# Blank products on TensorE between projection and attention, and an earlier place for the lifted row

**Profile.** One profiled execution on the slowest core, in us unless ns is written; L12 is line 12 of the kernel. 1 busy time (PEld: TensorE's weight loads), 2 busy tenths in 40 slices (PEclk: granted clock), 3 DMA queues, 4 the chain that ended last, 5 costly groups with the idle time before them and its releaser, 6 DMA issues. The chain is left out here.

```text
span 1930.1 us, 32190 instructions
## 1 busy us (share of the span) xinstructions
PE 1792.5 (93%) x11318; PEld 1087.1 (56%) x11318; DVE 1140.8 (59%) x1428; ACT 977.0 (51%) x1894; POOL 776.9 (40%) x1086
## 2 busy tenths in 40 slices
PE   6878999999999999999999775999999999999996
PEld 5733333333333333333333464888888888888885
DVE  5578778787877868778787465333333333333336
ACT  6614566666666666566666771333333333333334
POOL 5643325354343544434443631333333333333324
PEclk9979999999999999999999996999999999999998
DMA  6656256383563825639233472226244562536343
GB/s 199 206 118 123 77 123 146 98 165 107 107 153 88 183 90 111 142 88 179 95 102 102 178 287 76 67 69 205 69 141 136 201 205 69 186 84 201 90 111 93
DMA packets 115010, 254.32 MB, mean 132 GB/s; under 512 B 13454, under 2 KB 64532, under 8 KB 110740
## 3 DMA queue, kind: packets, MB, share of 16 engines
q1 hardware_dynamic: 92140, 205.70, 37.9%
q0 software_dynamic: 22720, 46.58, 10.0%
HBM read 167.17 MB, written 85.07 MB: 131 GB/s over the span
## 5 line engine op out<-in xcount | busy, mean ns | idle before, releaser
L834 ACT ACTIVATE at_probs<-at_ps_s 128x512 f32<-128x512 f32 (+3 forms) x1280 | 595.9, 536 | 378.7 <-PE at_ps_s L779 216.0
L859 DVE TENSOR_REDUCE at_mx<-at_ps_m 128x2 f32<-128x1024 f32 (+3 forms) x640 | 658.8, 1062 | 151.0 <-PE at_ps_m L735 84.9
L1427 PE MATMUL mx_ps_xz<-w_buf,mx_h_hi 128*128 x1420 | 454.4, 401 | 2.6 <-DVE mx_h_lo L1563 2.6
L779 PE MATMUL at_ps_s<-at_q,at_k 108*128 108x512 bf16 (+3 forms) x1280 | 372.9, 359 | 24.9 <-DVE at_q L877 15.3
L735 PE MATMUL at_ps_m<-at_k,at_q 96*128 96x512 bf16 (+3 forms) x1280 | 364.0, 357 | 22.9 <-DVE at_mx L859 15.2
L797 PE MATMUL at_ps_o<-at_probs,at_v 128*32 128x512 f32 (+3 forms) x2560 | 305.6, 550 | 3.4 <-ACT at_o_t L842 1.2
L779 PEld LDWEIGHTS at_ps_s<-at_q,at_k 108*128 108x128 bf16 x1280 | 107.8, 98 | 352.8 <-ACT at_probs L834 241.3
L1427 PEld LDWEIGHTS mx_ps_xz<-w_buf,mx_h_hi 128*128 128x128 f32 x1420 | 258.1, 189 | 55.5 <-issue 3.2
L1427 PE MATMUL mx_ps_xz<-w_buf,mx_h_lo 128*128 x710 | 283.1, 399 | 0.0
L1582 DVE TENSOR_TENSOR mx_a_lo<-mx_ps_ho,mx_a_hi 128x512 fp32r<-128x512 f32 x71 | 49.1, 692 | 316.7 <-ACT mx_a_hi L1544 316.7
L735 PEld LDWEIGHTS at_ps_m<-at_k,at_q 96*128 96x128 bf16 x1280 | 115.6, 100 | 129.4 <-DVE at_mx L859 40.7
(11 more groups left out here) (207 smaller groups left out, 2373.5 us busy)
## 6 DMA issues: line engine op xcount, KB each, us to landing
wexp<-ex_out SPq DMA_DIRECT2D x96, 512.0 KB, 2.9
w_buf<-wexp SPq DMA_DIRECT2D x32, 1536.0 KB, 12.7
ex_raw<-win_t SPq DMA_DIRECT2D x80, 256.0 KB, 7.3
ex_taps<-taps_t SPq DMA_DIRECT2D x64, 256.0 KB, 5.3
qk_parts<-pj_part SPq DMA_DIRECT2D x32, 384.0 KB, 3.0
at_q<-qk_parts SPq DMA_DIRECT2D x42, 256.0 KB, 9.9
at_k<-qk_parts SPq DMA_DIRECT2D x42, 256.0 KB, 10.3
sb_res<-x SPq DMA_DIRECT2D x8, 512.0 KB, 7.3
```

The costliest lines, as they stand in the source:

```text
L779: ins = pe.matmul(ps_s[:, s % S_BANKS, 0:width], kb[b][0:S_ROWS, h, u * P:(u + 1) * P], qb[b][0:S_ROWS, h, q0:q0 + width], start=True, sto ...
L834: act.activation(probs[:, unit % 2, h, 0:width], ps_s[:, s % S_BANKS, 0:width], ACT.Exp, scale=SCORE_SCALE).then_inc(exped, 1)
L859: dve.tensor_reduce(mx[:, q % 2, qt, 2 * pair:2 * pair + 2, ch], ps_m[:, slot, :, 0:width], AX.X, ALU.max).then_inc(slot_read, 1)
L1427: ins = pe.matmul(out, a[:, h[0], h[1]], z, start=first and k == 0, stop=last and k == 2)
```

**Starting point.**

| | before |
|---|---|
| median time | 1934.08 us |
| profiled execution, its own time | 1932.13 us |
| its span | 1930.1 us |
| TensorE (PE) busy | 1792.5 us, 93% |
| DVE busy | 1140.8 us, 59% |
| ScalarE (ACT) busy | 977.0 us, 51% |
| GpSimd (POOL) busy | 776.9 us, 40% |
| mean granted TensorE clock | 0.968 |

**Computes.**

```python
x = x + attention(layernorm(x), Wq, Wk, Wv)     # causal softmax, 16 heads of 16, x is (2, 2048, 256)
x = x + x_norm @ (w_ternary * scale)            # x_norm = layernorm(x), as in each line
x = x + mixture(layernorm(x), ...)              # 8 experts, the best 2 of each token
x = x + x_norm @ (w_ternary * scale)

def attention(x, Wq, Wk, Wv):
    q, k, v = (einsum('bse,hed->bhsd', x, W) for W in (Wq, Wk, Wv))
    scores = einsum('bhsd,bhtd->bhst', q, k) / sqrt(16)
    scores = where(tril, scores, -inf)
    return einsum('bhst,bhtd->bhsd', softmax(scores), v)

w_ternary = clip(round(weight / scale), -1, 1)
scale = maximum(mean(abs(weight)), 1e-5)
```

**Patch.** Blank products are bf16 products of the identity with itself, 128 by 128, written to PSUM where the next real product starts anew. 24 stand behind the projection, after waits on its evictions, and 30 behind the sum for the scale; four stand ahead of each max step of the lead-in, and 14 ahead of each of the first three lifts, which is one in the lead-in and two behind it. In the lead-in's list the place moves up to stand directly behind its lift; there a max step stood between them. The list is shared by all engines.

```diff
+                def blanks(n):
+                    for _ in range(n):
+                        pe.matmul(ps_p[:, 0, 0:P], env["identb"][:], env["identb"][:], start=True, stop=True)
+
                 pe.wait_ge(norm.low_done_s, SBLK)
+                pe.wait_ge(first_done, SBLK * 4)
+                pe.wait_ge(rest_done, SBLK * 4 + 4)
+                blanks(24)
                 pe.wait_ge(f_summed, 1)
                 pe.matmul(norm.ps_t[:, 0, 0, 0:1], env["ones"][:], abcopy[:], start=True, stop=True).then_inc(f_total, 1)
+                blanks(30)
...
 def attention_prologue(lead):
 
-    return with_lifts(max_stream()[:lead])
+    out = with_lifts(max_stream()[:lead])
+    for at, step in enumerate(out):
+        if step[0] == "place":
+            while out[at - 1][0] != "lift":
+                out[at - 1], out[at] = out[at], out[at - 1]
+                at -= 1
+    return out
...
+                def blanks(n, slot):
+                    for _ in range(n):
+                        pe.matmul(ps_m[:, slot, 0, 0:P], identb[:], identb[:], start=True, stop=True)
+
                 def lift(slot, n):
 
+                    if n < QBLK - 1:
+                        blanks(14, slot)
                     pe.wait_ge(nm_ready, n + 1)
...
                     if step[0] == "max":
+                        blanks(4, k % 2)
                         max_step(step, k % 2, 0, 0)
```

**Outcome.** The edit hardly moved the run time (-0.4%).

The changed kernel takes 1925.71 us (median of 13 runs, 1920.26 to 1928.98) against 1933.25 us for the kernel before in the same series: ratio 0.996, interval 0.9949 to 0.9971, or 7.7 us less (5.6 to 9.9 us). The profiled execution took 1925.12 us.

A forecast was written before the change was run, and what follows sets the result against it. Bounds up to the first exponential: the vector engine's chain and a low-clocked TensorE. Terms of 1.7, 1.7, 0.3 and 2.5 us made 6.2; with blank costs against it and 0.5 for later dips, 6 us: 1928.0 us, range 1922.5 to 1933.5.

The forecast's parts named there:

- The total, 6 us, and the time, 1928.0 us: Whole kernel: the earlier start of attention should reach the end, 6 us less; time 1928.0 us, range 1922.5 to 1933.5.
- 6.2 us were counted: Set-up of attention to about 126 us: earlier place, held clock, first score and faster stretch from 118 us, together 6.2 us.
- The clock dips near 140 and 175 us may shrink: 0.5 us: Behind the lead-in: the two later falls of the granted clock may shrink, counted as 0.5 us.
- a cost of 0.3 us at each of the two lifts: Lifts two and three: the 14 blanks ahead of each delay their readings by some 0.3 us each.
- The earlier place removes the wait and the reduction: 1.7 us: Lead-in: the place directly behind the reading takes a reduction and its wait off the path, 1.7 us.
- Reductions, first products and transposes save 1.7 us, the first score 0.3 us: Lead-in, if blanks hold the clock: three reduction waits of 0.5 us, first products and transposes save some 1.7, first score 0.3.
- From 118 to 126 us, where TensorE is full at half clock, 2.5 us: First scores and exponentials: at full clock the vector engine's reductions become the bound instead of TensorE, counted as 2.5 us.
- The 54 blanks fit into waits: Behind the projection: blanks cost about 0.06 us each at full clock, but these 54 fit into waits.
- Everything after is at full clock, so the lead reaches the end: After the lead-in: a fixed order at full clock, so the earlier start should reach the end, 6 us.

**Why the prediction was right in its total and wrong in its terms.**

**The main cause.** The largest single part of the 7.7 us comes from the 14 blank products ahead of the second and of the third lift: left out of the whole change, they cost some 5 us. A lift is TensorE's transposition of a block's row maxima; DVE then reads it out of PSUM (the reading) and copies it into q (the place), and only then can that block's scores start. The lead is how much earlier the same instruction starts than in the kernel before. The blanks keep the clock at 1.00 behind the second lift and shorten or remove its fall behind the third. From the second place to the fourth, the profiled executions took:

| kernel | us | mean granted clock there | blanks ahead of lifts two and three |
|---|---|---|---|
| before | 79.14 | 0.91 | no |
| earlier place alone | 79.65 | 0.91 | no |
| whole change without these blanks | 80.31 | 0.91 | no |
| whole change | 76.39 | 0.98 | yes |
| these blanks alone | 75.73 | 0.98 | yes |
| these blanks and the earlier place | 74.30 | 1.00 | yes |
| all blanks, place where it was | 75.95 | 0.98 | yes |
| whole change without the 54 behind the projection | 74.95 | 1.00 | yes |

No execution of one kind reaches into the other; the means are 79.7 and 75.5 us, 4.2 us apart. The time also follows the clock: the two executions at 1.00 are the shortest. The timed runs agree: these blanks alone brought the ratio to 0.9983 (0.9967 to 0.9998), 3.3 us less, and the whole change without them lost most of its gain (0.9986, interval 0.9974 to 0.9999, against 0.996, interval 0.9949 to 0.9971).

The traces of the kernel before and of the changed one alone would have told another story: there the lead is 5.15 us at the second place, and only 2.75 us are added up to the fourth. But in the whole change without these blanks a lead of 5.13 us at the second place was worth 2.7 us in the timed runs. The mean granted clock of whole executions misleads in the same way. Its median over the timed runs was 0.965 in the kernel before, 0.9675 with these blanks alone and 0.9705 with everything but them, so the rest of the change took away more of the low clock than these blanks and gained no more time, 2.7 us against 3.3 us.

How the blanks work is seen in TensorE's rows at the second lift, where only rows with idle time ahead of them are printed here. Without the blanks, in the kernel before:

```profile
137.20 0.60 PE L735 MATMUL at_ps_m<-at_k,at_q 96*128 96x512 bf16 x2 [0.20 <-DVE at_mx L859]
...
138.70 0.38 PE L746 MATMUL at_ps_m<-sb_identb,at_nm 128*12 128x128 bf16 x4 [0.90 <-POOL at_nm L685]
...
139.68 0.23 PE L735 MATMUL at_ps_m<-at_k,at_q 96*128 96x128 bf16 x1 [0.60 <-DVE at_mx L859]
...
141.96 1.04 PE L779 MATMUL at_ps_s<-at_q,at_k 108*128 108x512 bf16 x2 [1.04 <-DVE at_q L877]
```

With them, in the kernel that has these blanks alone:

```profile
135.57 0.61 PE L741 MATMUL at_ps_m<-at_k,at_q 96*128 96x512 bf16 x2 [0.20 <-DVE at_mx L871]
...
136.92 0.95 PE L750 MATMUL at_ps_m<-sb_identb 128*128 128x128 bf16 x14 [0.75 <-DVE at_mx L871]
...
138.72 0.60 PE L741 MATMUL at_ps_m<-at_k,at_q 96*128 96x512 bf16 x2 [0.19 <-DVE at_lift_row L884]
...
140.33 0.60 PE L791 MATMUL at_ps_s<-at_q,at_k 108*128 108x512 bf16 x2 [1.01 <-DVE at_q L889]
```

TensorE waits anyway: 0.90 us for the cut maxima, 0.60 us for a free slot, about 1 us for the place. The blanks put 0.95 us of work into this chain of waits and push the rest closer together. They do not delay the scores: from the max products in the first row to the scores in the last, 4.76 us pass in both. The pair of scores then takes 0.60 us and not 1.04 us, and with the clock at 1.00 the steps behind it run faster in the same way (the next pair of max products 0.60 us and not 1.06 us).

**Point by point.**

- *The total, 6 us, and the time, 1928.0 us.* Measured were 7.7 us and 1925.71 us; direction and range held. That the total came so near is in part luck, as errors of both signs cancelled. In the profiled executions the stretch up to the second place (the lead-in, which is the 11 max steps with the first lift and place, and the first scores) gave 5.15 us where 6.2 us were counted, and the two later lifts gave 2.75 us where their terms nearly cancelled; 1.0 us was lost behind the fourth place, where no loss was counted.
- *The clock dips near 140 and 175 us may shrink: 0.5 us.* This is the step that failed, by its size. With a cost of 0.3 us at each of the two lifts it was practically nothing in the sum. In the traces of the two kernels the term is 2.75 us (79.14 less 76.39), in the comparison of all eight traces 4.2 us, the cost of the blanks included. The delay was foreseen rightly: in the changed kernel the second reading waits 0.24 us for the transposes behind the blanks, at 134.51 us. But it did not reach the scores, as the rows above show.
- *The earlier place removes the wait and the reduction: 1.7 us.* In the trace this was right: from the reading to the place it was 2.22 us before and 0.46 us after, 1.76 us less. The place itself came 1.97 us earlier. In the time the earlier place was worth about 3 us where the later blanks were there too (ratio 0.9967 with both against 0.9983; 0.996 against 0.9976 with all blanks; the intervals overlap), and nothing without any blanks (1.0009).
- *Reductions, first products and transposes save 1.7 us, the first score 0.3 us.* Too high: the first reading came 0.21 us earlier (114.63 us against 114.84 us), and with the earlier place alone, at a clock of 0.50, it came at 114.69 us. The first exponential came 2.13 us earlier, where the terms up to there make 3.7 us. The waits ahead of the pairs of reductions fell by little, from 0.49 to 0.38 and 0.34 us and at the longest pair from 0.48 to 0.18 us, since four blanks and the products still have to follow the release of a slot, and the negation came only 0.69 us earlier. The 14 blanks ahead of the first lift then took 0.48 us of that back: the reading came 1.04 us after DVE was free, against 0.56 us before.
- *From 118 to 126 us, where TensorE is full at half clock, 2.5 us.* TensorE was full but for 122 to 124 us, where it was busy for 1.32 us. The lead grew from 2.13 us at the first exponential to the first one of the 256-column tile (130.15 us before against 124.81 us), a lead of 5.34 us, so by 3.2 us. But this, too, was an execution in which the clock held. With the same lead-in, but the place put back or the 54 blanks left out, it fell near 112.9 and 114.4 us; without blanks in the lead-in it came back at 126.8, 120.2, 122.5 and 127.5 us. So how much of the 7.7 us the lead-in's own blanks bring stays open: 0.9967 without them and 0.996 with all overlap in their intervals.
- *The 54 blanks fit into waits.* Right, but they also brought nothing that can be measured in the time: without them the ratio was 0.9962.
- *Everything after is at full clock, so the lead reaches the end.* The first half is wrong. The stretch from the fourth place to the last, which the change does not touch, took from 826.65 to 834.63 us in the eight profiled executions. In it, seven intervals between neighbouring places (the fourth to the fifth and every fourth from there) took 14.8 us where the clock did not fall in them, and 15.7 to 16.1 or 17.0 to 17.2 us where it did, by how long it stayed low.

The rows show it. At the last of the seven, TensorE's timeline in the kernel before:

```profile
933.02 0.61 PE L779 MATMUL at_ps_s<-at_q,at_k 108*128 108x512 bf16 x2 [1.66 <-DVE at_q L877]
```

And the same instructions behind the same wait of 1.66 us in the changed kernel, at half speed:

```profile
924.61 1.03 PE L800 MATMUL at_ps_s<-at_q,at_k 108*128 108x512 bf16 x2 [1.66 <-DVE at_q L898]
```

The granted clock was 1.00 from 935 to 940 us before, and 0.58 from 927 to 932 us after. This interval took 17.2 us in place of 14.8 us. So the lead of the changed kernel shrank in that execution from 7.9 us at the fourth place to 6.05 us at the last; behind attention 0.9 us came back, and its span is 6.9 us shorter. The Trainium skill, on the page "TensorE: Matmul & The Clock Gate", Part 1 (The HAM clock gate), says of the start of a kernel that the same kernel ran 6, 11 or 14 matmuls at the low clock in different runs; the traces here show such a variation in the middle of a kernel, with the 14.8 and 17.2 us above.

The kernel with the earlier place alone led by 3.26 us at its fourth place and lost it all later. This isn't fully explained. Its clock was no higher in the timed runs either (a median of 0.964, against 0.965 before), so it was not that one profile alone; but why an earlier start should bring no time at all stays open.

**What to carry to other kernels.**

Where TensorE stands in a chain of short waits, blank products ahead of the next real step can be worth more than they take (here twice one microsecond of them brought some four), because it is the work behind the chain that pays for a fallen clock: the pair of scores took 1.04 us in place of 0.60 us. Look for such spots in the granted clock of stretches of a few microseconds, not in the busy share. Leave out each group of blanks by itself: here 28 of 140 carried the largest single part, and 54 did nothing measurable in the time. And before a lead in one trace is called a gain, compare stretches that the change didn't touch; here the same 830 us of work differed by up to 8 us between profiled executions.

**What was not expected of the hardware.**

At the second lift the clock fell behind waits each of which was at most 1.2 us long (in the whole change without the later blanks: 0.90, 0.60 and 1.21 us within some 4 us), not only behind the long pause at the end of the projection. And with equal instructions behind an equal wait of 1.66 us it fell in one execution and not in another, which made 2.4 us of difference in the interval.
